# Moving the first tile's opening steps of a GNN + FFN kernel into the preparation stage, and the quantisation of the FFN weights into a later search

### What does this kernel compute?

```python
def _layernorm(x): return (x - mean(x)) / sqrt(var(x) + 1e-05)

# graph layer: x is (10000, 1024), 12500 edges and one self loop for each node
h = einsum('nd,od->no', _layernorm(x), W) + b
deg = zeros(n).at[row].add(1.0)
norm = deg[row] ** -0.5 * deg[col] ** -0.5
x = x + segment_sum(norm[:, None] * h[col], row, n)

# FFN: D = 1024, H = 64
def _quant_act_int8(x):                             # one scale for the whole tensor
    amax = maximum(quantile(abs(x), 1.0 - 0.005), 1e-05)
    s = 127 / amax
    return clip(round(x * s), -128, 127) / s
def _quant_w_ternary(w):
    gamma = mean(abs(w)) + 1e-05
    return clip(round(w / gamma), -1.0, 1.0) * gamma
h = _layernorm(_layernorm(x)) * ln_g + ln_b
h = gelu(_quant_act_int8(h) @ _quant_w_ternary(w1).T)
x = x + _quant_act_int8(h) @ _quant_w_ternary(w2).T
```

### What does the change do?

- The buffers, PSUM tiles and semaphores of the layers block that the first tile needs are allocated before the preparation. To make room, the one-hots of the degree count (hot_lo, hot_hi) are laid over the rows' buffers (rows_a, rows_b), the chunks of W are turned in three PSUM tiles in place of two (prod[0], prod[1], zT[1]), and the small counts share zT[0].
- In the preparation, the loads of the first four tiles are issued once the degree count has read its one-hots. Statistics, z, the neighbours' halves, the turning, yhi and ylo of tile 0 run between and behind the chunks of W. The gather of neighbour rows no longer waits for the table dis to be stored; only the gather of dg does. The first two chunks of W are turned ahead of the table's 40 matmuls.
- In the layers block, TensorE starts with the first half of tile 0's product, turns tile 1, and then does the second half. The other engines start at step -1 in place of -3.
- The ternary FFN weights leave the preparation. In range1 they are loaded, summed (ScalarE, TensorE), scaled and rounded on GpSimd while the search's rounds run, and turned on TensorE between rounds 16 and 17. VectorE waits for the sums and computes the scales just before its first round.

```diff
 
-    def gather(pool, t):
+    def gather(pool, t, table=None):
 
         o, j = t.po, t.half
...
+        if table:
+            pool.wait_ge(*table)
         pool.indirect_dma_start(dg[:, o:o + 1], None, dis_dram[:, :],
...
+    mid = ExitStack()
+    rows_a, rows_b = sb(mid, "rows_a", [P, 7, D]), sb(mid, "rows_b", [P, 8, D])
+    xs, z32, zg32 = rows_a[:, 0:4, :], rows_a[:, 4:6, :], rows_a[:, 6, :]
+    hs, vs = rows_b[:, 0:4, :], rows_b[:, 4:6, :]
+    zghi, zglo = (rows_b[:, k, :].bitcast(F16).rearrange("p (o d) -> p o d", o=2) for k in (6, 7))
+    yhi, ylo = sb(mid, "yhi", [P, 2, D], F16), sb(mid, "ylo", [P, 2, D], F16)
+    hit = sb(mid, "hit", [P, 2, GROUP], F16)
...
+    def load_x(sp, t):
+        after(sp, S["x1_ready"], t.t - 3)
+        rows = TAIL if t.last else P
+        if t.last:
+            src = x_in[LAST * P:N, :]
+        else:
+            src = x_in[bass.ds(t.t * P, P), :]
+        sp.dma_start(xs[0:rows, t.slot, :], src).then_inc(loaded[t.slot], 16)
...
+    def neighbours_low(pool, t):
+        pool.wait_ge(S["g_high_ready"], t.half + 1)
+        pool.wait_ge(S["g_z_ready"], t.half + 1)
+        after(pool, S["turned"], t.t - 2)
+        nc.gpsimd.tensor_tensor(zglo[:, t.po, :], zg32, zghi[:, t.po, :], ALU.subtract).then_inc(S["g_low_ready"], 1)
+        if t.plus(4).within(0, TILES):
+            after(pool, S["g_low_ready"], t.plus(4).half - 1)
+            gather(pool, t.plus(4))
+
...
+        hot_lo = rows_a[0:EP, :, :].rearrange("p k d -> p (k d)").bitcast(BF16)[:, 0:EC * P].rearrange("p (c t) -> p c t", t=P)
+        hot_hi = rows_b[0:EP, :, :].rearrange("p k d -> p (k d)").bitcast(BF16)[:, 0:EC * 2 * TILES]\
+            .rearrange("p (c t) -> p c t", t=2 * TILES)
...
+        pw = [prod[0], prod[1], zT[1]]
+        pdeg, ptab, pcnt = zT[0][:, 0:2 * TILES], zT[0][:, 512:512 + 3 * PAIRS], zT[0][:, 640:752]
...
                 sp.dma_start(lnb[:, :], lnb_in.partition_broadcast(P)).then_inc(s_small, 16)
+                sp.wait_ge(s_deg, 1)
+                for k in range(4):
+                    load_x(sp, Tile(0, k))
                 sp.wait_ge(s_inv, 1)
                 sp.dma_start(dis_dram.rearrange("(p t) a -> p (t a)", t=TILES), dis8[:, :]).then_inc(s_tab, 16)
...
                 pool.wait_ge(s_at, 1)
-                pool.wait_ge(s_tab, 16)
-                gather(pool, Tile(0, 0))
+                gather(pool, Tile(0, 0), (s_tab, 16))
                 gather(pool, Tile(0, 2))
+                neighbours_low(pool, Tile(0, 0))
 
             @block.scalar
...
                     nc.scalar.activation(wn[:, k, :], wn[:, k, :], ACT.Identity, bias=wsum[:, k:k + 1]).then_inc(s_wp, 1)
-                act.wait_ge(s_small, 64)
-                nc.scalar.activation(junk[0:H, :], w1n[:, :], ACT.Abs, accum_out=small[0:H, 4:5]).then_inc(s_abs, 1)
-                act.wait_ge(s_abs, 1)
-                nc.scalar.activation(junk[:, 0:DC * H], w2n[:, :, :].rearrange("p k h -> p (k h)"), ACT.Abs,
-                                     accum_out=small[:, 5:6]).then_inc(s_abs, 1)
                 act.wait_ge(s_sum, 1)
                 nc.scalar.activation(degs[:, 0, :], degs[:, 3, :], ACT.Sqrt).then_inc(s_std, 1)
                 act.wait_ge(s_sc, 1)
 
                 def high(d):
                     act.wait_ge(s_wt, d + 1)
-                    nc.scalar.activation(Whi[:, d, :], pw[d % 2][:, :], ACT.Copy, scale=small[:, 2:3]).then_inc(s_whi, 1)
-
-                high(0)
-                high(1)
-                act.wait_ge(s_tt, 1)
-                nc.scalar.activation(w1T[:, :, :].rearrange("p k h -> p (k h)"), pt[:, 0:DC * H], ACT.Copy).then_inc(s_tc, 1)
-                act.wait_ge(s_tt, 2)
-                nc.scalar.activation(w2T[:, :], pt[:, :], ACT.Copy).then_inc(s_tc, 1)
-                for d in range(2, DC):
+                    nc.scalar.activation(Whi[:, d, :], pw[d % 3][:, :], ACT.Copy, scale=small[:, 2:3]).then_inc(s_whi, 1)
+
+                t = Tile(0, 0)
+                for d in range(5):
                     high(d)
+                root(act, "x", "x_stats_ready", "x_std_ready", t, 1, 1.0, eps_x)
+                high(5)
+                root(act, "g", "g_stats_ready", "g_std_ready", t, 1, 1.0, eps_x)
+                own_z(act, t)
+                neighbours_z(act, t)
+                high(6)
+                high(7)
+                y_high(act, t)
 
...
 
-                def turn_ternary():
-                    pe.wait_ge(s_tq, 2)
+                def turn_w(d):
+                    if d >= 3:
+                        pe.wait_ge(s_whi, d - 2)
+                        pe.wait_ge(s_wlo, d - 2)
                     for k in range(DC):
-                        last = nc.tensor.matmul(pt[:, k * H:(k + 1) * H], w1q[:, k * P:(k + 1) * P], identb[0:H, 0:H],
+                        last = nc.tensor.matmul(pw[d % 3][:, k * P:(k + 1) * P], wn[:, k, d * P:(d + 1) * P], identf[:, :],
                                                 start=True, stop=True, is_transpose=True)
-                    last.then_inc(s_tt, 1)
-                    pe.wait_ge(s_tc, 1)
-                    for k in range(DC):
-                        last = nc.tensor.matmul(pt[:, k * P:(k + 1) * P], w2q[:, k, :, :].rearrange("p a h -> p (a h)"),
-                                                identb[:, :], start=True, stop=True, is_transpose=True)
-                    last.then_inc(s_tt, 1)
-
-                pe.wait_ge(s_const, 14)
...
                 last.then_inc(s_deg, 1)
+                pe.wait_ge(s_wp, DC)
+                turn_w(0)
+                turn_w(1)
                 fill_table()
-                pe.wait_ge(s_abs, 2)
-                pe.wait_ge(s_rank, 2)
-                nc.tensor.matmul(pcnt[:, 90:91], ones[0:H, :], small[0:H, 4:5], start=True, stop=True)
-                nc.tensor.matmul(pcnt[:, 91:92], ones[:, :], small[:, 5:6], start=True, stop=True).then_inc(s_gs, 1)
-                pe.wait_ge(s_wp, DC)
-                for d in range(DC):
-                    if d == 2:
-                        turn_ternary()
-                    if d >= 2:
-                        pe.wait_ge(s_whi, d - 1)
-                        pe.wait_ge(s_wlo, d - 1)
-                    for k in range(DC):
-                        last = nc.tensor.matmul(pw[d % 2][:, k * P:(k + 1) * P], wn[:, k, d * P:(d + 1) * P], identf[:, :],
-                                                start=True, stop=True, is_transpose=True)
-                    last.then_inc(s_wt, 1)
+                for d in range(2, DC):
+                    turn_w(d)
+                turn_over(pe, Tile(0, 0))
 
             @block.vector
             def _(dve):
                 st = Steps(dve, s_dve)
                 v = nc.vector
                 dve.wait_ge(s_edges, 32)
-                dve.wait_ge(s_const, 14)
+                dve.wait_ge(s_const, 13)
 
...
-                low(0)
-                low(1)
-
-                dve.wait_ge(s_gs, 1)
-                st.link(v.tensor_scalar(gam[:, :], pcnt[:, 90:92], 1.0 / (H * D), EPS_Q, ALU.mult, ALU.add))
-                st.link(v.reciprocal(small[:, 8:10], gam[:, :]))
-                for n, (w, q, rows) in enumerate(((w1n[:, :], w1q[:, :], H), (w2n[:, :, :], w2q[:, :, 0, :], P))):
-                    st.link(v.tensor_scalar(w, w, small[0:rows, 8 + n:9 + n], MAGIC, ALU.mult, ALU.add))
-                    st.link(v.tensor_scalar(w, w, MAGIC - 1.0, MAGIC + 1.0, ALU.max, ALU.min))
-                    if n == 0:
-                        v.tensor_scalar(q, w, -MAGIC, None, ALU.add).then_inc(s_tq, 1)
-                    else:
-                        st.link(v.tensor_scalar(q, w, -MAGIC, None, ALU.add))
-                v.tensor_copy(w2q[:, :, 1, :], w2q[:, :, 0, :]).then_inc(s_tq, 1)
-
-                for d in range(2, DC):
+                t = Tile(0, 0)
+                for d in range(3):
                     low(d)
+                x_stats(dve, st, t)
+                g_stats(dve, st, t)
+                x_coef(dve, st, t)
+                g_coef(dve, st, t)
+                for d in range(3, DC):
+                    low(d)
+                y_low(dve, t)
 
...
                     if k.within(0, TILES):
                         multiply(k)
 
-                for k in range(-1, SAMPLE + 2):
+                multiply(Tile(0, 0), range(DC // 2))
+                turn_over(pe, Tile(0, 1))
+                multiply(Tile(0, 0), range(DC // 2, DC))
+                for k in range(1, SAMPLE + 2):
                     step(Tile(0, k))
-                turn_over(Tile(0, SAMPLE + 3))
+                turn_over(pe, Tile(0, SAMPLE + 3))
                 multiply(Tile(0, SAMPLE + 2), range(DC - 1))
                 pe.wait_ge(S["y_low_ready"], SAMPLE + 3)
...
+                steps_over(dve, step, -1, LO, HI, LAST + 3, st=st, per=per, between=bracket, late=late, late_per=3 * 4)
+    mid.close()
...
             def _(sp):
+                sp.dma_start(w1n[:, :], w1_in).then_inc(s_small, 16)
```

(144 more changed lines are left out.)

170 lines of the change are left out of this document (40 added, 130 removed).

### What does the profiler show before the change?

The page is one execution under the profiler, slowest core; times in us unless marked ns, Lnnn a source line. Parts: engine busy times, 40 slices in busy tenths (PEclk is TensorE's granted clock), DMA queues, the critical chain, the costliest instruction groups (busy, mean ns, idle before and its releaser), DMA issues. The chain is left out here.

```text
span 1455.1 us, 24852 instructions
## 1 busy us (share of the span) xinstructions
PE 1148.3 (79%) x7475; PEld 631.7 (43%) x7475; DVE 1234.8 (85%) x2598; ACT 737.3 (51%) x969; POOL 619.6 (43%) x387
## 2 busy tenths in 40 slices
PE   1659999999999999999999999999900888213232
PEld 1535554555555555555555555555500666100000
DVE  8656799988999899988998889888657999778887
ACT  7335475656566666665666566656410899100000
POOL 1126555565656565656565656565520233000000
PEclk9779999999999999999999999999955899655555
DMA  4134344444444444444444444443230898789999
GB/s 162 31 105 144 129 147 131 152 162 145 163 154 158 145 159 144 159 144 159 144 159 144 159 144 159 144 159 117 87 129 6 319 379 314 308 332 403 404 415 391
DMA packets 77577, 273.14 MB, mean 188 GB/s; under 512 B 11068, under 2 KB 11076, under 8 KB 77540
## 3 DMA queue, kind: packets, MB, share of 16 engines
q1 hardware_dynamic: 59236, 210.74, 40.8%
q10 hardware_dynamic: 11264, 40.97, 6.9%
q0 software_dynamic: 7040, 21.00, 4.7%
HBM read 149.74 MB, written 122.92 MB: 187 GB/s over the span
## 5 line engine op out<-in xcount | busy, mean ns | idle before, releaser
L868 PE MATMUL prod<-Whi,yhi 128*128 128x512 f16 x1264 | 376.6, 380 | 0.7 <-DVE ylo L957 0.7
L868 PE MATMUL prod<-Wlo,yhi 128*128 128x512 f16 x1264 | 376.5, 380 | 0.0
L868 PE MATMUL prod<-Whi,ylo 128*128 128x512 f16 x1264 | 376.3, 380 | 0.0
L746 POOL TENSOR_TENSOR hs<-hs,lng 128x1024 f32<-128x1024 f32 x79 | 188.9, 2391 | 102.5 <-ACT hs L798 101.6
L739 POOL TENSOR_TENSOR zglo<-zg,zghi 128x1024 f16<-128x1024 f32 x40 | 85.3, 2132 | 279.0 <-ACT zghi L773 249.2
L748 POOL TENSOR_TENSOR hs<-hs,lnb 128x1024 f32<-128x1024 f32 x79 | 188.8, 2390 | 6.2
L868 PEld LDWEIGHTS prod<-Wlo,yhi 128*128 128x128 f16 x1264 | 123.6, 98 | 149.6 <-issue 0.6
L868 PEld LDWEIGHTS prod<-Whi,ylo 128*128 128x128 f16 x1264 | 123.6, 98 | 149.6 <-issue 0.6
L868 PEld LDWEIGHTS prod<-Whi,yhi 128*128 128x128 f16 x1264 | 120.4, 98 | 131.6 <-issue 1.1
L852 PE MATMUL zT<-ident,z 128*128 128x128 f32 x632 | 148.6, 280 | 20.2 <-POOL zglo L739 17.2
L921 DVE SCALAR_TENSOR_TENSOR mask<-vs,brk 128x1024 f32<-128x1024 f32 (+1 forms) x75 | 150.8, 2011 | 1.9 <-ACT vs L807 1.9
(11 more groups left out here) (269 smaller groups left out, 1887.8 us busy)
## 6 DMA issues: line engine op xcount, KB each, us to landing
xs<-in_x SPq DMA_DIRECT2D x78, 512.0 KB, 4.5
x_rows<-x SPq DMA_DIRECT2D x78, 512.0 KB, 2.9
h_rows<-hs SPq DMA_DIRECT2D x78, 512.0 KB, 4.5
h_in<-h_rows SPq DMA_DIRECT2D x78, 512.0 KB, 5.3
x_resident<-x_rows SPq DMA_DIRECT2D x40, 512.0 KB, 14.9
out_rows<-x_resident ACTq DMA_DIRECT2D x40, 512.0 KB, 5.7
o_x<-x_rows SPq DMA_DIRECT2D x38, 512.0 KB, 6.6
out_rows<-o_x ACTq DMA_DIRECT2D x38, 512.0 KB, 6.7
```

The lines of the kernel that those rows point to most:

```text
L746: nc.gpsimd.tensor_tensor(hs[:, b.slot, :], hs[:, b.slot, :], lng[:, :], ALU.mult).then_inc(S["h1_ready"], 1)
L868: last = nc.tensor.matmul(prod[t.odd][:, hh], y[:, t.odd, dd], W[:, d, hh], start=(d == 0 and y is yhi and W is Whi), stop=(d == DC - 1 an ...
```

### How long did it take before?

| what | value |
|---|---|
| time, median of 3 runs | 1450.02 us (1449.73 to 1452.18) |
| the profiled execution's own time | 1456.81 us |
| its span | 1455.1 us |
| PE busy | 1148.3 us (79%) |
| DVE busy | 1234.8 us (85%) |
| ACT busy | 737.3 us (51%) |
| POOL busy | 619.6 us (43%) |

### Faster or slower?

Run time went down by 0.75%.

| | before | after |
|---|---|---|
| median of 4 timed executions | 1450.8 us (1449.73 to 1452.18) | 1439.93 us (1438.77 to 1441.2) |
| the profiled execution's own time | 1456.81 us | 1439.98 us |
| its span | 1455.1 us | 1438.3 us |

The ratio of the times is 0.9925, 95% interval 0.9908 to 0.9942: 10.9 us, or 0.75%, faster. The forecast was 18.5 us faster, 1431.5 us, in a range that ended at 1439, so the direction held and the size did not. The two profiled executions differ by more, 16.8 us, and that difference between 16.8 and 10.9 turns out to be a part of the answer.

The account below looks back on a forecast made before the run. The prediction took TensorE as the limit in the steady layers block; 16 us there plus 4 in the preparation less 1.5 in range1 made 18.5 us saved, so 1431.5 us, range 1427 to 1439.

Parts of the forecast that it names:

- TensorE passes a head start on to the end: Steady layers block: TensorE, busy 897.0 of 900 us, limits, so an earlier start comes off the end almost whole.
- The head start would be 16 us in the layers block and 4 us in the preparation: Layers block opens with tile 0 ready, saving about 16 us; the preparation ends earlier, saving 4 us more.
- The 14.7 us allowed for the product in a block that opens ready: Layers block's opening: half product, tile 1's turning, other half; about 12.2 us at full clock, 14.7 allowed for a slow start.
- The preparation would end at about 70 us: Preparation: ternary weights' detour (TensorE idle 7.4 us) out, tile 0's steps in; end estimated at about 70 us.
- The late first subtraction might recur in the new place: First zglo on GpSimd, now in the preparation: its late start might recur, about 7 us, giving 1438; a likely small miss.
- Range1 pays back 1.5 us: Range1, now with the FFN weights' work: 1 us lost before VectorE's rounds plus 0.5 us for lengthened rounds.
- The wait for the weights' sums: Range1's start: VectorE ready after 6.5 us; weights' load, sums, total and scales take some 7.5 us, so 1 us lost.
- The lengthening of rounds: Range1's search: rounds lengthened by GpSimd and TensorE work beside them, 0.5 us added.
- GpSimd's work or the wait ahead of round 16 might hold up the search by 25 us: Range1: strongest way to a slower kernel, search held up more than the start gains, about 1456 us; slower had chance 0.02.

### Why was the prediction wrong in its size?

The main cause of the measured gain of 10.9 us (1450.8 to 1439.93): the first product of the layers block, which TensorE limits from then on, is used 16 us earlier (at 86.0 us, not 102.0, in the profiled executions nearest to the medians). Nearly all of this is the filling of the pipe that the block no longer does: from its opening to that use it took 29.3 us before and 13.9 after. The preparation, with the FFN weights out and the first tile's steps in, ended only 0.6 us earlier (72.7 to 72.1). Range1, which now carries the work on the FFN weights, takes 3.5 us longer. 16.0 less 3.5 is 12.5; the pair ended 11.7 us apart.

1. **TensorE passes a head start on to the end: right.** TensorE was busy 877.0 of 880 us at full clock after the change. From the use of the first product to the opening of range1 it took 974.2 us, against 973.8 to 975.8 in five executions of before.

2. **The head start would be 16 us in the layers block and 4 us in the preparation, 20 in all: too large.** Measured against the execution nearest to the median: 15.4 and 0.6, 16.0 in all. Against the very execution that the forecast was read from it is 19.2 us, so the larger error is in the time that was subtracted from. The forecast took the use of the first product, 105.2 us, from one profiled execution that had taken 1456.81 us, 6 us above the median of the timed ones, and counted its gain down from the median. Five profiled executions of the kernel before use the first product at 105.2, 104.1, 101.8, 101.9 and 102.0 us. The late ones had a granted clock of 0.72 in the stretch from 40 to 71 us, the others 0.78 to 0.83, and a preparation that ended 1.7 to 2.8 us later; 1.5 us of that arose where 40 matmuls, starting at 44.1 us in all five, took 3.8 to 3.9 us in place of 2.27. The rest of the 3.2 us, 1.5 us, lies behind the opening: in that execution GpSimd's first tensor_tensor came 12.0 us after the instruction that configures it, in the others 10.2 to 10.8. So 3.2 us of the expected gain were a property of that execution. The forecast had both numbers before it, 1456.81 and 1450.02, and should have asked which stage held the 6.8 us. The 14.7 us allowed for the product in a block that opens ready were about right: 13.9, and 13.8 to 15.4 from TensorE's first matmul in four profiled kernels with the first tile's steps moved.

3. **The preparation would end at about 70 us: 2 us too early.** It ended at 72.1, and the kernel used its first product at 86.0, where the forecast's own sum gives 85.2 (105.2 less 20). With the FFN weights alone moved the preparation ended at 62.4, so the first tile's steps put 9.7 us back into it. What the sum left out of them is the first tensor_tensor of GpSimd. Its input was ready at 60.8 us and it began at 63.46, 2.6 us late; 7.6 us without a visible instruction stood ahead of it. With one 128x1 tensor_tensor placed in GpSimd's idle stretch ahead of the gathers, the 7.1 us were paid there, the subtraction began at 60.88, and the kernel took 1436.23 us. The same tiny instruction behind the gathers changed nothing (1440.31 us). The Trainium skill, page "GPSIMD Engine Reference", section "2.1 Instruction dispatch", says that the first call to a freshly loaded kernel pays a load of about 6 us with no visible instruction in the profile. The trace agrees in kind and is a little above it: from the configuring instruction to the first tensor_tensor it took 6.9 to 7.7 us in five executions in which the DMA engines were busy 1 to 14% of that time, and 10.2 to 12.0 us in six with four loads of x in flight (48 to 61%), 12.0 of them in the execution that the forecast was read from (74.5 to 86.48). That the transfers lengthen it is read from these runs and was not varied by itself.

4. **The late first subtraction might recur in the new place, for 7 us: a third of that.** It was named as a likely small miss with a time of 1438. It did recur; 2.6 us of it were on the path.

5. **Range1 pays back 1.5 us: it paid 3.5 in the pair, and up to 4.6 in other profiled executions with the same work in it.** The wait for the weights' sums was put at 1 us and took 1.9: VectorE's first round began 8.4 us after the opening, not 6.5. The load of the weights landed only 4.8 us after the opening, and ScalarE's two sums, two one-column matmuls and the scales stood behind it. The lengthening of rounds was put at 0.5 us and took 1.6: with GpSimd at work, single VectorE instructions of one and two columns took 0.88 and 0.93 us in place of 0.22 and 0.16. With the work moved behind the rounds and done by VectorE, the first round began 6.5 us after the opening and the gaps of the first rounds were 1.74 us (the first 1.87), so it is GpSimd's work and not the loads of h2, which were in flight in both; nor is it TensorE's turnings, as the gaps of the rounds beside them stayed at 1.74. The Trainium skill, page "GPSIMD Engine Reference", section "8. Key points", says that GpSimd shares its SBUF interfaces with VectorE and that instructions in a 2-port mode or with two SBUF inputs contend. The trace agrees for the instruction with two SBUF inputs (0.88 us against 0.22), while the 632-column count beside it stayed at 0.87 us throughout. Not every overlap cost something: 2.4 us later the same instruction took 0.22 us again, with GpSimd's 3.67 us instruction still running by the profile. The one that took 0.93 us reads a single tensor of two columns, and no run here tells what held it.

6. **GpSimd's work or the wait ahead of round 16 might hold up the search by 25 us: it did not.** GpSimd was done with the weights at 1081.4 us, round 16 began at 1098.0, and TensorE's turnings fitted between rounds.

Taken alone, the move of the FFN weights made the kernel 4.8 us faster (1445.64 us, ratio 0.9966, interval 0.9951 to 0.9981). The steps of the first tile bring the other 5.7 us.

Summed up, the forecast of 18.5 us loses 3.2 us to the execution that it started from, 0.8 us to the late end of the preparation (the first product used at 86.0, not 85.2) and 2.0 us to range1, which leaves 12.5.

What stays open: by the medians the gain is 10.9 us and by the pair of executions above 11.7; all five profiled executions of the kernel before lie above its median, by 1 to 6 us, and which stage is shorter in its 1450 us executions was not caught in a profile. The blocks behind range1 alone took 329.1 to 331.8 us in those five, and 330.9 after the change.

### What carries over to other kernels?

Before sums are worked out from one profiled execution, hold its own time against the timed ones; a gap of several us sits in some stage, and if it is the stage of the change, it will be booked as gain. When work is moved beside a latency-bound loop, price both the wait at the loop's door and what the helping engine takes from the loop's short instructions, since here these cost more than twice the forecast. If GpSimd's first instruction of a kind stands on the path, issue a tiny one of that kind in an idle stretch first, ahead of the gathers rather than behind them.

### What did the runs show of the hardware?

- GpSimd's first tensor_tensor is preceded by 7.0 to 7.8 us without a visible instruction, once in the program. From its MODIFY_POOL_CONFIG it took 6.9 to 7.7 us, and 10.2 to 12.0 us in the six executions in which four 512 KB loads were issued at the same moment. Later gathers of the same engine do not bring it back: with a tiny one ahead of two gathers, the 128x1024 one behind them started 0.1 us after its input was ready.
- The same program in the same preparation got a granted clock of 0.72 in two executions and 0.78 to 0.83 in three, from 40 to 71 us, and the stage's end moved by 2.8 us (74.6 to 71.8). The same 40 matmuls took 3.8 to 3.9 us in the two and 2.27 us in the three.
- GpSimd's tensor_scalar on 64x1024 float32 beside VectorE's rounds took 1.11 us (multiply and add), 3.67 us (maximum and minimum) and 2.78 us (add, into bf16); VectorE's own took 0.74, 0.69 and 0.68 us.
